# Graph attention layer on 8 cores: statistics two tiles per instruction, low halves scaled on ScalarE, and another order of queues

### Which function is being tuned?

```python
def reference(x, adj, L0_gnn_W_gcn, L0_gnn_W_att, L0_gnn_a_att):
    ...
    # logmap0, proj and expmap0 are the maps of the hyperboloid with curvature c = 1
        logx = logmap0(x, c)
        Wx = logx[:, 1:] @ W_gcn
        tmp = jnp.concatenate([jnp.zeros((N, 1), x.dtype), Wx], axis=1)
        fun7 = proj(expmap0(tmp, c), c)
        h_in = logmap0(fun7, c)
        h = h_in @ W_att
        F_ = h.shape[1]
        e = h @ a_att[:F_] + (h @ a_att[F_:]).T
        att = jnp.where(adj > 0, e, MASK_FILL)
        att = jax.nn.softmax(att, axis=1)
        h_prime = att @ h
        emb = jax.nn.elu(h_prime)
        emb = proj(emb, c)
        out = expmap0(jax.nn.sigmoid(logmap0(emb, c)), c)
        return out
    h = jnp.maximum(_layernorm(x, axis=-1), 0.0)
    x = x + _L0_gnn_ref(h, adj, 1, L0_gnn_W_gcn, L0_gnn_W_att, L0_gnn_a_att)
    return x
```

### Which lines change?

Statistics: bn_stats keeps separate figures for the elements at even and at odd places. It now reads two tiles interleaved (element 0 of one, element 0 of the other, ...), so one instruction over 256 elements gives mean and variance of both tiles, and the arithmetic that joined the halves of one tile is gone. The squares of groups 4, 5 and 6 come from the same instruction over z on VectorE, those of 0 to 3 and 7 from ScalarE (before: 0 to 5 on ScalarE, 6 and 7 by a custom instruction on VectorE). Low halves: ScalarE scales zhi by delta for seven groups, and VectorE adds zlo four tiles at a time; group 7 is done as before. No group has a third term, so that 64 products stand in the sum instead of 72. The adjacency is asked for as soon as group 1 of x has landed, all eight groups in a row, instead of one by one behind the high halves. The queues of TensorE, ScalarE and VectorE are ordered anew. The declarations of semaphores are left out here.

```diff
--- before.py
+++ after.py
@@ -22,7 +22,7 @@
 WEIGHTS_AFTER = 2
 
 
-EDGES = (0, 2, 1, 1, 1, 1, 1, 1)
+ADJ_AFTER = 1
 
 
 TERMS = 3
@@ -30,13 +30,10 @@
 COLS = TERMS + PROBES
 
 
-THIRD = (3, 5)
-
-
-EARLY = 3
-
-
-DVE_SQUARES = (6, 7)
+ALONE = (7,)
+
+
+DVE_SQUARES = (4, 5, 6)
 
 EPS = 2.0 ** -23
 ROOT_EPS = (EPS * (EPS + 2.0)) ** 0.5
...
@@ -116,8 +113,10 @@
         wa2, W2 = col("wa2", 1), sb("W2", [P, F])
         wsq, need, wsq_junk = col("wsq", 1), col("need", 1), col("wsq_junk", PROBES)
 
-        stats = sb("stats", [P, TILES, 6])
-        nmean, s, ls, y, ty = (col(n) for n in ("nmean", "s", "ls", "y", "ty"))
+
+        pairs, zpairs = sb("pairs", [P, TILES // 2, 6]), sb("zpairs", [P, TILES // 2, 6])
+        stats, zstats = (of[:, :, :].rearrange("p k (e s) -> p (k e) s", s=3) for of in (pairs, zpairs))
+        s, ls, y, ty = (col(n) for n in ("s", "ls", "y", "ty"))
         t1, t2, v, rv, zq, r, rr, root, zz, m1, lw, L2, Ly, c, ds, dd = (col(n) for n in (
             "t1", "t2", "v", "rv", "zq", "r", "rr", "root", "zz", "m1", "lw", "L2", "Ly", "c", "ds", "dd"))
         pp, w, rw, dw, delta, ic, iq = (col(n) for n in ("pp", "w", "rw", "dw", "delta", "ic", "iq"))
...
@@ -193,9 +192,9 @@
         def part(g):
             return int(g >= SPLIT)
 
-        def thirds(g):
-
-            return sum(n <= g for n in THIRD)
+        def pair(of, k, first):
+
+            return of[:, 2 * k:2 * k + 2, first:F].rearrange("p t f -> p f t")
 
         block = ctx.enter_context(nc.Block())
 
@@ -260,14 +259,10 @@
                 pool.wait_ge(s2_ready, turn + 1)
                 pool.tensor_tensor(nn[:, :], s2[:, :], power[:, 0, :], ALU.pow).then_inc(nn_ready, 1)
 
-            n = 0
-            for g in range(GROUPS):
-                if g == GROUPS - 2:
-                    split_c(0)
-                pool.wait_ge(zhi_ready, g + 1)
-                for _ in range(EDGES[g]):
-                    edges(n)
-                    n += 1
+            pool.wait_ge(x_in[ADJ_AFTER], 16)
+            for n in range(GROUPS):
+                edges(n)
+            split_c(0)
             split_c(1)
             mean_terms(0)
             pool.wait_ge(power_set, 1)
@@ -305,7 +300,7 @@
             def lengths(b):
                 act.wait_ge(s_ready, sum(g not in DVE_SQUARES for g in range(PARTS[b + 1])))
                 if b == 1:
-                    act.wait_ge(dve_s_ready, 1)
+                    act.wait_ge(dve_s_ready, len(DVE_SQUARES))
                 step(act.activation(ls[:, batch(b)], s[:, batch(b)], ACT.Ln))
                 act.activation(y[:, batch(b)], ls[:, batch(b)], ACT.Exp, scale=-0.5).then_inc(y_ready, 1)
 
@@ -323,12 +318,13 @@
                 act.activation(pp[:, batch(b)], dd[:, batch(b)], ACT.Exp, bias=negD[:, :]).then_inc(p_ready, 1)
 
             def corrections(g):
-                if g in THIRD:
-                    act.wait_ge(delta_ready, part(g) + 1)
-                    act.wait_ge(iq_ready, part(g) + 1)
-                    for t in range(g * GT, (g + 1) * GT):
-                        last = act.activation(zlo2[:, t, :], zhi[:, t, :], ACT.Copy, scale=delta[:, t:t + 1])
-                    last.then_inc(third_ready, 1)
+                if g in ALONE:
+                    return
+                act.wait_ge(delta_ready, part(g) + 1)
+                act.wait_ge(iq_ready, part(g) + 1)
+                for t in range(g * GT, (g + 1) * GT):
+                    last = act.activation(zlo2[:, t, :], zhi[:, t, :], ACT.Copy, scale=delta[:, t:t + 1])
+                last.then_inc(scaled, 1)
 
             def mean_row(turn):
                 act.wait_ge(mean_made, turn + 1)
@@ -336,39 +332,40 @@
                 act.wait_ge(mW_made, turn + 1)
                 act.activation(mW[0][:, :], pMW, ACT.Copy).then_inc(mW_kept, 1)
 
-            high(0)
             for g in range(GROUPS):
-                if g + 1 < GROUPS:
-                    high(g + 1)
+                high(g)
                 if g == SPLIT:
+                    roots(0)
+                if g == SPLIT + 1:
                     logarithms(0)
+                if g == GROUPS - 1:
+                    weights_of(0)
+                    keep_zT(g - 1)
                 squares(g)
-                if g == SPLIT + 1:
-                    weights_of(0)
-                keep_zT(g)
-                if g == 2:
+                if g == SPLIT - 1:
+                    lengths(0)
+                if 0 < g < GROUPS - 1:
+                    keep_zT(g - 1)
+                if g == 3:
                     act.wait_ge(w_in, 16)
                     act.activation(wsq_junk[:, :], wg_s[:, 1:1 + PROBES], ACT.Square,
                                    accum_out=wsq[:, :]).then_inc(wsq_ready, 1)
-                if g == SPLIT - 1:
-                    lengths(0)
-                    roots(0)
+            keep_zT(GROUPS - 1)
             lengths(1)
             roots(1)
             corrections(0)
+            logarithms(1)
             corrections(1)
-            logarithms(1)
+            weights_of(1)
             corrections(2)
-            weights_of(1)
             corrections(3)
             for b in range(2):
                 act.wait_ge(probed, PARTS[b + 1])
                 act.activation(probe_sq[:, batch(b), :], pProbe[b][:, :, TERMS:COLS], ACT.Square).then_inc(
                     probe_squared, 1)
+            mean_row(0)
             for g in range(SPLIT, GROUPS):
                 corrections(g)
-                if g == SPLIT:
-                    mean_row(0)
 
             def finish(turn):
                 act.wait_ge(summed, turn + 1)
@@ -409,19 +406,34 @@
         def _(dve):
             step, col_step = Chain(dve, dve_step), Chain(dve, column_step)
 
-            def statistics(t):
-                if t in (0, GT // 2):
-                    dve.wait_ge(x_first[t // (GT // 2)], 16)
-                elif t % GT == 0:
-                    dve.wait_ge(x_in[t // GT], 16)
-                return dve.bn_stats(stats[:, t, :], xs[:, t, :])
+            def statistics(g):
+                for k in range(g * GT // 2, (g + 1) * GT // 2):
+                    if g == 0:
+                        dve.wait_ge(x_first[k], 16)
+                    elif k % 2 == 0:
+                        dve.wait_ge(x_in[g], 16)
+                    dve.bn_stats(pairs[:, k, :], pair(xs, k, 0)).then_inc(stats_ready, 1)
+                    yield
 
             def centre(g):
-                dve.wait_ge(mean_ready, g + 1)
                 for t in range(g * GT, (g + 1) * GT):
-                    dve.tensor_scalar(z[:, t, :], xs[:, t, :], nmean[:, t:t + 1], 0.0, ALU.add,
+                    dve.wait_ge(stats_ready, t // 2 + 1)
+                    dve.tensor_scalar(z[:, t, :], xs[:, t, :], stats[:, t, 1:2], 0.0, ALU.subtract,
                                       ALU.max).then_inc(z_ready, 1)
                     yield
+
+            def squares(g):
+                dve.wait_ge(z_ready, (g + 1) * GT)
+                for k in range(g * GT // 2, (g + 1) * GT // 2):
+                    last = dve.bn_stats(zpairs[:, k, :], pair(z, k, 1))
+                    yield
+                step.start(last)
+                step.end()
+                q = group(g)
+                step(dve.scalar_tensor_tensor(t1[:, q], zstats[:, q, 1], F - 1.0, zstats[:, q, 1], ALU.mult,
+                                              ALU.mult))
+                dve.tensor_tensor(s[:, q], t1[:, q], zstats[:, q, 2], ALU.add).then_inc(dve_s_ready, 1)
+                yield
 
             def low(g):
                 dve.wait_ge(zhi_ready, g + 1)
@@ -453,14 +465,7 @@
                 q, chain = batch(b), col_step
                 end = PARTS[b + 1]
 
-                dve.scalar_tensor_tensor(t2[:, q], stats[:, q, 2], F * 1e-5, stats[:, q, 5], ALU.add, ALU.add)
-                chain.start(dve.tensor_tensor(t1[:, q], stats[:, q, 1], stats[:, q, 4], ALU.subtract))
-                yield
-                chain.end()
-                chain.start(dve.scalar_tensor_tensor(t1[:, q], t1[:, q], F / 4.0, t1[:, q], ALU.mult, ALU.mult))
-                yield
-                chain.end()
-                chain.start(dve.tensor_tensor(v[:, q], t1[:, q], t2[:, q], ALU.add))
+                chain.start(dve.tensor_scalar(v[:, q], stats[:, q, 2], F * 1e-5, None, ALU.add))
                 yield
                 chain.end()
                 chain.start(dve.reciprocal(rv[:, q], v[:, q]))
@@ -477,7 +482,7 @@
                 chain.end()
                 dve.scalar_tensor_tensor(rr[:, q], r[:, q], 1.0, r[:, q], ALU.add, ALU.mult).then_inc(rr_ready, 1)
                 yield
-                for _ in range(16 if b == 0 else 0):
+                for _ in range(2 if b == 0 else 0):
                     yield
                 dve.wait_ge(y_ready, b + 1)
                 chain.start(dve.tensor_tensor(ty[:, q], s[:, q], y[:, q], ALU.mult))
@@ -492,13 +497,11 @@
                 dve.wait_ge(zz_ready, b + 1)
```

(204 more changed lines are left out.)

### What did one profiled run look like?

One profiled execution on the slowest core, in us unless ns is written; L12 is line 12 of the kernel. 1 busy time (PEld: TensorE's weight loads), 2 busy tenths in 40 slices (PEclk: granted clock), 3 DMA queues, 4 the chain that ended last, 5 costly groups with the idle time before them and its releaser, 6 DMA issues.

```text
span 72.9 us, 1120 instructions; the slowest of 8 cores (72.1 to 72.9 us)
## 1 busy us (share of the span) xinstructions
PE 35.3 (48%) x298; PEld 21.7 (30%) x298; DVE 53.7 (74%) x277; ACT 32.4 (44%) x112; POOL 11.7 (16%) x32
## 2 busy tenths in 40 slices
PE   0000237606467006952999839999999750000000
PEld 0000216506355006751256314553343540000000
DVE  0099992999998979689990999999994349516630
ACT  3303699318679995860007309215200461593100
POOL 5100072002020236020000030003600000504100
PEclk9999999999999999999999999999999999655555
DMA  0899965998999999999991000000000000000030
GB/s 0 274 170 257 232 246 146 124 160 130 171 166 151 155 166 155 169 187 175 144 214 25 4 0 0 9 0 0 0 0 0 0 0 0 0 9 0 9 131 17
DMA packets 2888, 6.92 MB, mean 95 GB/s; under 512 B 320, under 2 KB 832, under 8 KB 2880
## 3 DMA queue, kind: packets, MB, share of 16 engines
q0 software_dynamic: 1152, 4.19, 36.7%
q1 hardware_dynamic: 1584, 2.49, 13.2%
q10 hardware_dynamic: 144, 0.13, 0.6%
HBM read 10.75 MB, written 0.26 MB: 151 GB/s over the span
## 4 chain that ended last, share of the span: by engine, by line
DVE 36%; PE 29%; ACT 11%; issue 10%; DMA 4%; POOL 2%; POOLq 1%; DVEq 0%; ACTq 0%
PE bank L812 21%; DVE sb_z L422 7%; DVE sb_stats L417 7%; DVE sb_arena L428 5%; DMA sb_xs<-x 4%; ACT sb_arena L302 3%; ACT sb_zT L296 3%; PE bank L798 3%; ACT sb_arena L290 2%; PE bank L900 2%; DVE sb_e L687 2%; DVE sb_zlo L564 1%; POOL sb_invl L259 1%; DVE sb_arena L569 1%; PE bank L905 1%
## 5 line engine op out<-in xcount | busy, mean ns | idle before, releaser
L798 PE MATMUL bank<-sb_id,sb_arena 128*128 128x128 f16 x64 | 8.3, 310 | 12.2 <-DVE sb_arena L428 12.2
L812 PE MATMUL bank<-sb_arena 128*128 128x512 f16 x40 | 11.9, 404 | 2.6 <-DVE sb_arena L557 2.5
L296 ACT ACTIVATE sb_zT<-bank 128x1024 f16<-128x1024 f16 x8 | 8.1, 1012 | 7.0 <-PE bank L798 7.0
L798 PEld LDWEIGHTS bank<-sb_id,sb_arena 128*128 128x128 f16 x64 | 6.5, 142 | 13.2 <-issue 9.2
L417 DVE BATCH_NORM_STATS2 sb_stats<-sb_xs 128x6 f32<-128x128 f32 x32 | 7.5, 282 | 3.7 <-DMA sb_xs<-x 3.7
L557 DVE TENSOR_SCALAR sb_arena<-sb_raw,sb_whi 128x512 f16<-128x512 bf16 x32 | 10.2, 353 | 0.0
L812 PE MATMUL bank<-sb_arena,sb_zlo 128*128 128x512 f16 x32 | 9.6, 410 | 1.0 <-DVE sb_zlo L564 1.0
L290 ACT ACTIVATE sb_arena<-sb_z 128x512 f16<-128x512 f32 x8 | 5.0, 624 | 8.5 <-DVE sb_z L422 8.5
L239 POOL DMA_DIRECT2D sb_raw<-adj x8 | 4.6, 581 | 22.7 <-ACT sb_arena L290 22.7
L422 DVE TENSOR_SCALAR sb_z<-sb_xs,sb_nmean 128x128 f32<-128x128 f32 x32 | 7.3, 282 | 0.1
L564 DVE SCALAR_TENSOR_TENSOR sb_zlo<-sb_arena,sb_delta 128x128 f16<-128x128 f16 x24 | 7.2, 364 | 0.0
(11 more groups left out here) (136 smaller groups left out, 60.7 us busy)
## 6 DMA issues: line engine op xcount, KB each, us to landing
sb_raw<-adj POOLq DMA_DIRECT2D x8, 512.0 KB, 9.8
sb_xs<-x SPq DMA_DIRECT2D x7, 256.0 KB, 7.3
sb_w_all<-weights SPq DMA_DIRECT2D x1, 257.0 KB, 5.6
out<-sb_res SPq DMA_DIRECT2D x2, 128.0 KB, 2.4
sb_xs<-x ACTq DMA_DIRECT2D x1, 128.0 KB, 3.1
sb_xs<-x SPq DMA_DIRECT2D x1, 128.0 KB, 2.9
```

The lines of the kernel that those rows point to most:

```text
L296: act.activation(zT[:, g % 2, :], pZT[g % 2], ACT.Copy).then_inc(zT_ready, 1)
L798: last = pe.transpose(pZT[g % 2][:, n * P:(n + 1) * P], split[:, g * GT + k, half, :], id16[:, :])
L812: return pe.matmul(pAgg[:, :], features, edges, start=start, stop=stop)
```

### How long did it take before?

| | before |
|---|---|
| median of 3 runs | 74.75 us (74.12 to 74.81) |
| the profiled execution, its own time | 74.68 us |
| span of its cores, first to last instruction | 72.1 to 72.9 us |
| mean granted TensorE clock of its cores | 0.912 to 0.933 |
| busy share: DVE, PE, ACT, POOL | 74%, 48%, 44%, 16% |
| busy of DVE in 20 to 32 us | 10.44 of 12 us |
| busy of PE in 48 to 56 us | 7.99 of 8 us |
| last sum over neighbours evicted from (ACT) | 56.72 us |

### What happened to the run time?

Run time went down by 7.7%.

The changed kernel takes 68.94 us (median of 4 runs, 68.88 to 69.05) against 74.78 us for the kernel before beside it (4 runs, 74.12 to 74.96): ratio 0.9235, 95% interval 0.9178 to 0.9293, a gain of 5.84 us. The spans of the cores, which were 72.1 to 72.9 us, are now 66.5 to 67.2 us.

What follows compares the result with a forecast made beforehand. VectorE was taken to bound the first half, then TensorE's neighbour sum; a dense part from about 39 us lasting 12.2 us ends the sum 5 us earlier, with 1 us counted for contention and the rest untouched: 70.7 us, range 68.6 to 73.8.

Steps and rivals of the forecast that it cites:

- The logarithm of the second batch: ScalarE's logarithm, at 39.64 us in the kernel before, was to come near 34 us with the last transposes moved ahead.
- The front: VectorE's work ahead of the dense part: cheaper statistics and mean arithmetic against added squares, about even or 2 us shorter.
- The order: TensorE's queue: last transposes behind the first group's sum delay the dense part; put ahead, it starts at about 39 us.
- The low halves: VectorE adding low halves four tiles at a time: about 0.5 us a group against 1.1, 3 us less over the stage.
- The dense part: TensorE's neighbour sum: 48 sums of 0.227 us and 1.3 us of small products, 12.2 us from about 39 us.
- Contention: Early adjacency loads take turns with x, whose last group lands near 28 us, 3 us late; 1 us counted as lost.
- The strongest way to slower: In the front, x starves worse and strided statistics take twice as long: 6 us later, 76 us; chance of slower 0.11.

### Why was the prediction right, and where it missed?

The prediction was that the neighbour sum would be evicted 5 us earlier and the kernel take 70.7 us (68.6 to 73.8); the eviction came 5.57 us earlier and the kernel takes 68.94 us, near the low end. The end came out close while two of its reasons did not hold as put, and part of that is luck. The logarithm of the second batch, foreseen near 34 us, came at 31.9; from there to the dense part it took 6.7 us, not 5. The two misses cancel, and the dense part began at 38.60 us where about 39 was foreseen.

**The main cause.** The kernel gained 5.84 us (74.78 to 68.94) because VectorE, which sets the pace nearly up to the end of the sum, got less work. Until the sum is evicted it is busy for 41.10 us instead of 46.17: 5.07 us less, and the eviction came 5.57 us earlier. In the changed kernel the chain of waits stays on VectorE until 46.4 us, 7.8 us into the dense part of TensorE (its products one behind another, up to the eviction), where the prediction reckoned that part by TensorE's products alone. Two pieces carry the gain, each shown by taking it back alone from the changed kernel. With the statistics of x one tile per instruction again it took 73.36 us, with the low halves on VectorE one tile at a time again 73.71 us. Beside them the changed kernel's ratio gives 69.4 and 69.3 us, so these are 3.9 and 4.4 us. They don't add (8.3 us together, more than the whole gain): each uncovers a wait that the others had hidden. What each would bring first, without the rest, was tried for the low halves only. Not tried alone were the squares by bn_stats, the third terms that were left out (64 products for 72) and the new weaving of VectorE's columns.

**The front, foreseen as even or 2 us shorter.** The first mask started 3.4 us earlier (33.70 to 30.26 us). This term was too small. Only 0.8 us of the 3.4 lie ahead of the last z, which ended at 28.1 us instead of 28.9, because the squares of three groups are paid there: 1.06 to 1.16 us each on the chain (about 0.7 and two small ones), as put. The other 2.6 us lie behind it. There the kernel before took 4.8 us to its first mask, for the squares of the last two groups, columns, a low half and a wait of 0.8 us for ScalarE; the changed kernel takes 2.2 us. What the new statistics bring is seen against the changed kernel with single statistics. Two tiles in one instruction take 0.34 us in a row where two instructions took 0.39, as put; that is 0.1 us a group. What counts more is that nothing stands between statistics and z: z begins at 4.70 us, 0.76 us after the first statistics, where in the kernel with single statistics it is 1.31 us (4.30 to 5.61), with two instructions of 0.18 us and their semaphores between. A group came to 0.45 us (3.6 us over eight).

**The order, foreseen as the start of it all.** The prediction held that the dense part started late because the last transposes stood behind the first group's sum. Moved alone in the kernel before, they came 5.3 us earlier and brought 1.4 us (73.63 against 75.07 us). This step failed as a cause: twelve masks and the columns between them, with three groups of low halves of 1.1 us each, kept VectorE busy until the dense part in any case, and only the 1.9 us in which it stood for the logarithm's result were there to win. In the changed kernel the same place is worth about as much: with the last transposes put back behind the first products, and two groups of masks ahead of the second batch's columns, it took 70.95 us, 1.6 us more.

**The low halves, foreseen as 0.5 us a group instead of 1.1.** They take 0.34 us in a row, and 28 scalings (8.6 us) went to ScalarE, which had been busy for only 5.8 of the 22 us from 34 to 56 us. The 3 us less on VectorE (7.2 to 4.2 us) came as put, and their condition was missing: it pays only if ScalarE's part is ahead of its use. In the old order, with the transposes already moved, the new way took 77.24 us, about 3.5 us more than without it. VectorE stood 4.5 us for the scaled halves and 2.4 us for the last probes, and the eviction came 2.3 us later; the rest of the 3.5 us lies outside the first and last instruction, and its cause stays open. In the changed kernel scaling starts at 32.53 us and VectorE's first addition is at 38.45, behind the second batch's columns.

**The dense part, foreseen as 12.2 us from about 39 us.** It ran from 38.60 to 51.15 us: 12.55 us. The terms 39 and 12.2 add up to 51.2 us, where the prediction wrote 51.5. The size is right, and what sets it is not TensorE alone: VectorE's masks and low halves hold the chain for the first 7.8 us of it.

**Contention, foreseen as 1 us lost.** The adjacency was asked for from 4.8 us on, and turns packet by packet were to land the last group of x near 28 us, 3 us too late. It landed by about 17 us on the slowest core: issued by 4.5 us, and the slowest load took 12.1 us; the largest on another core was 15.4 us, so by about 20 us. VectorE wants it at 25.3 us. Why the turns cost less than foreseen is not shown. With the adjacency asked for as late as before, the changed kernel took 69.18 us, ratio 0.9245 against 0.9235. So the early adjacency neither costs nor buys. This 1 us, with the 0.6 us by which the eviction came earlier than the 5 us foreseen, makes up most of the 1.8 us by which 70.7 was too high.

**The strongest way to slower** had two conditions, x starved by 6 us and strided statistics twice as long. Neither came: 256 interleaved elements took 0.34 us in a row and 128 adjacent ones 0.20 us, so the second 128 cost 0.14 us or 1.1 ns each. The Trainium skill, "Vector Engine (DVE) Microarchitecture Reference", section 5.2, states about 1.04 ns per column for built-in one-source operations, and that a one-source operation whose read alternates every element between two regions 16 KiB apart (writing one word for two read) kept its full rate. The trace agrees with that rate at 1.1 ns, with tiles only 512 bytes apart.

### What carries over to other kernels?

Find the engine that is full ahead of the dense part, and count everything that it does up to there; a queue place that looks like the cause may be worth only as much as that engine stands idle (at most 1.9 us here, of 5.3 us moved). Work split over two engines pays when the first half is done well ahead of the second half's turn in its queue: the same way of making low halves was worth 4.4 us in one order and cost about 3.5 us in another (some 2 us of it within the spans of the cores). Small instructions that join or finish a statistic stand on the path with their semaphores (two of 0.18 us held up z by 0.43 us); an instruction that gives the final figures at once saved more here than its own duration shows (0.45 us a group, of which 0.1 by its duration).

### What did the runs show of the hardware?

- bn_stats over two tiles interleaved, each element 128 floats from the next, took 0.336 us in a row for 256 elements and gave separate figures for both tiles. No run reads 256 adjacent elements, so the stride can be judged by the rate alone: the second 128 elements cost 0.14 us, where 128 adjacent ones take 0.20 us with all that is fixed.
- An fp16 addition of two tensors over 512 elements took 0.336 us in a row. The subtraction over 512 elements with an fp32 source took 0.60 us. The Trainium skill, "VectorE: DVE Perf Modes", section "The perf-mode tier table", states that tensor_tensor runs at twice the rate on bf16 operands in SBUF and at the single rate on fp32 ones; the two durations, for fp16 and for one fp32 source, fit these rates.
- TensorE's granted clock was at full speed (2.4 GHz) in the changed kernel from 38.60 us to the end of the sum, with records of 379 ns for a product. The first products, started between 30.7 and about 37 us, have records of up to 634 ns, as long as those under the low clock that is told next, although the profile reads a granted clock of 1.00 there too. So the length of a product's record is worth a look beside the granted clock.
- In the changed kernel with its low halves back on VectorE one tile at a time, TensorE was busy for 0.95 and 1.04 us of two stretches of 2 us, and on the slowest core the clock was then at 0.63 and 0.52 of it for 4 us, near the lower level of 1.2 GHz, though its queue was full again; the other seven cores, with TensorE busy for 1.8 to 2.3 us of the same 4, stayed at 1.00. Products took 0.44 us instead of 0.22 (records of 634 ns). So a feeding engine that falls behind can cost twice, once for the wait and once for the clock after it.
